# Attention in units of three score banks, with one bank for PV and one shared by projections and transposes of maxima

## What was changed

A unit is now up to three full banks of scores. Per head there are 24 units instead of 40, of 2, 5, 7 and 10 units in the four groups. The partly filled diagonal blocks are packed: two of 256 columns share a bank, and one of 384 shares a bank with one of 128. Scores take 2 x 3 banks, PV one bank, and projections and transposes share the last one. The eight transposes of two groups are made together, twice a head, and reduced in one operation. The running maximum is split by the pieces of a packed bank, and three maxima are kept side by side and folded to two. The copy of the PV bank follows the group's last exponential by one unit instead of three.

```diff
-EBN = 8
-LAG = 5
+EBN = 6
+UNITS = 24
+KV_AT = (0, 5, 7, 12, 14, 17, 19, 22)
+TP_AT = (9, 2)
...
+def group_banks(g):
+    full = lambda c, tri: ("f", [(0, 512, c, 0, tri)])
+    banks = [full(c, False) for i in range(4 * g) for c in (i, 16 + i)]
+    d = 4 * g
+    banks += [full(d, True), full(16 + d, False)]
+    banks.append(("m", [(0, 256, d + 2, 256, True), (256, 256, 18 + d, 256, False)]))
+    for c in (d, 16 + d):
+        banks.append(("s", [(0, 384, c + 1, 128, c == d), (384, 128, c + 3, 384, c == d)]))
+    return banks
...
-    PSS = enter(nc.psum_tensor("pss", [128, 2, 2, 512], F32))
-    PSV = enter(nc.psum_tensor("psv", [128, 2, 512], F32))
+    PSS = enter(nc.psum_tensor("pss", [128, 2, 3, 512], F32))
+    PSV = enter(nc.psum_tensor("psv", [128, 512], F32))
     PSK = enter(nc.psum_tensor("psk", [128, 512], F32))
-    PST = enter(nc.psum_tensor("pst", [128, 1024], BF16))
+    leave(1)
+    PST = enter(nc.psum_tensor("pst", [128, 8, 128], BF16))
...
+    def tp_step(u):
+        if u % UNITS == TP_AT[0] and u < NU:
+            return 2 * (u // UNITS)
+        if u % UNITS == TP_AT[1] and u >= UNITS:
+            return 2 * (u // UNITS) - 1
+        return None
...
         def pv(x):
             e.wait_ge(s_sex, x.u + 1)
-            if x.first and x.grp >= 2:
-                e.wait_ge(s_ys, x.grp - 1)
+            if x.first and x.grp >= 1:
+                e.wait_ge(s_ys, x.grp)
...
-        def transposed_max(grp):
-            e.wait_ge(s_mrg, grp + 1)
+        def transposed_max(n, kevs):
+            e.wait_ge(s_mrg, 2 * n + 2)
+            e.wait_ge(s_kev, kevs)
...
+        kvs, tps = 16, 0
+        for u in range(NU + 3):
             if u < NU:
                 scores(units[u])
-            n = kv_step(u)
-            if n is not None:
-                e.wait_ge(s_kev, n - 8)
-                kv(n, PSK[:, :])
-            if ended(u - LAG) is not None:
-                transposed_max(ended(u - LAG))
+            if kv_step(u) is not None:
+                e.wait_ge(s_kev, kvs - 8)
+                if tps:
+                    e.wait_ge(s_mx, tps)
+                kv(kv_step(u), PSK[:, :])
+                kvs += 1
+            if tp_step(u) is not None:
+                transposed_max(tp_step(u), kvs - 8)
+                tps += 1
             if 2 <= u < NU + 2:
                 pv(units[u - 2])
...
-                e.activation(EB[:, u % EBN, :, 0:x.w], PSS[:, u % 2, :, 0:x.w], AF.Exp,
+                e.activation(EB[:, u % EBN, 0:x.nb, :], PSS[:, u % 2, 0:x.nb, :], AF.Exp,
                              scale=SCALE96).then_inc(s_sex, 1)
-            if ended(u - 3) is not None:
-                ys(ended(u - 3))
+            if ended(u - 1) is not None:
+                ys(ended(u - 1))
...
-        for u in range(NU + LAG + 2):
+        for u in range(NU + 3):
+            if kv_step(u) is not None:
+                kv_out(kv_step(u), PSK[:, :])
+            if tp_step(u) is not None:
+                max_out(tp_step(u))
             if u < NU:
                 e.wait_ge(s_sex, u + 1)
                 running_max(units[u])
             if ended(u) is not None:
                 merge(ended(u))
...
-            if u >= 40 and u % 40 == 38 and u < NU:
-                normalise(u // 40 - 1)
+            if u >= UNITS and u % UNITS == 22 and u < NU:
+                normalise(u // UNITS - 1)
```

More of the change, by code:

```diff
@@ L123, with __init__ @@
 class Unit:
-    def __init__(self, u, h, g, j, chunk, first, final):
-        self.u, self.h, self.g, self.chunk = u, h, g, chunk
+    def __init__(self, u, h, g, banks, first, final):
+        self.u, self.h, self.g, self.first, self.final = u, h, g, first, final
         self.grp = 4 * h + g
[L129 to L132, removed]
+        self.nb = len(banks)
+        self.kinds = [kind for kind, _ in banks]
+        self.segs = [(b,) + seg for b, (_, segs) in enumerate(banks) for seg in segs]
+        self.joined = first and g > 0
+        self.ops = []
+def group_banks(g):
[7 more added lines that the diff above has]
+    return banks
 def attn_units():
@@ L139, in attn_units @@
         for g in range(4):
-            n = 4 * g + 4
+            banks = group_banks(g)
+            n = (2, 5, 7, 10)[g]
+            cut = [min(3 * i, len(banks)) for i in range(n + 1)]
+            if g == 1:
+                cut[4] = 11
             for i in range(n):
-                units.append(Unit(len(units), h, g, i - 4 * g if i >= 4 * g else None, i,
-                                  i == 0, i == n - 1))
-    maxed = 0
+                units.append(Unit(len(units), h, g, banks[cut[i]:cut[i + 1]], i == 0, i == n - 1))
+    taken = 0
     for x in units:
-        x.alone = not (x.first and x.g)
-        maxed += x.alone
-        x.n_max = maxed if x.alone else maxed + 1
+        last_whole = x.g > 0 and x.kinds == ["f"] * 3 and units[x.u + 1].kinds != ["f"] * 3
+        x.full = x.kinds.count("f")
+        x.ones = x.kinds.count("s")
+        if x.full and not x.joined:
+            x.ops.append("copy" if x.first else "join" if units[x.u - 1].joined else "full")
+        if last_whole:
+            x.ops.append("fold")
+        if "m" in x.kinds:
+            x.ops.append("two")
+        if x.ones:
+            x.ops += ["wide", "thin"]
+        taken += len(x.ops)
+        x.n_max = taken
+    for x in units:
+        if x.joined:
+            x.n_max = units[x.u + 1].n_max - len(units[x.u + 1].ops) + 1
     return units
@@ L238, in build_program @@
     leave(2)
-    PSS = enter(nc.psum_tensor("pss", [128, 2, 2, 512], F32))
-    PSV = enter(nc.psum_tensor("psv", [128, 2, 512], F32))
+    PSS = enter(nc.psum_tensor("pss", [128, 2, 3, 512], F32))
+    PSV = enter(nc.psum_tensor("psv", [128, 512], F32))
     PSK = enter(nc.psum_tensor("psk", [128, 512], F32))
-    PST = enter(nc.psum_tensor("pst", [128, 1024], BF16))
-    leave(4)
+    leave(1)
+    PST = enter(nc.psum_tensor("pst", [128, 8, 128], BF16))
+    leave(3)
     xtile = sb("xtile", [128, 4, E], F32)
@@ L267, in build_program @@
     QH = sb("qh", [128, 2, 2048], BF16)
-    EB = sb("eb", [128, EBN, 2, 512], BF16)
-    M = sb("m", [128, 2, 2, 512], BF16)
+    EB = sb("eb", [128, EBN, 3, 512], BF16)
+    M = sb("m", [128, 2, 3, 512], BF16)
     MF = sb("mf", [128, 2, 512], BF16)
@@ L308, in kv_step @@
     def kv_step(u):
-        if u >= NU:
-            return None
[L313 to L316, removed]
+        h, i = u // UNITS, u % UNITS
+        if h >= 14 or i not in KV_AT:
+            return None
+        return 16 * (h // 2 + 1) + 8 * (h % 2) + KV_AT.index(i)
+    def tp_step(u):
[4 more added lines that the diff above has]
+        return None
     def ended(u):
@@ L535, in scores @@
             kt = 2 * ((x.h // 2) % 2) + x.h % 2
[L536 to L542, removed]
+            for b, at, w, chunk, off, tri in x.segs:
+                ins = e.matmul(PSS[:, x.u % 2, b, at:at + w], K[0:112, kt, chunk * 128:chunk * 128 + 128],
+                               QH[0:112, x.h % 2, x.g * 512 + off:x.g * 512 + 512],
+                               start=True, stop=not tri)
+                if tri:
+                    ins = e.matmul(PSS[:, x.u % 2, b, at:at + 128], idb[:], trib[:],
+                                   start=False, stop=True)
             ins.then_inc(s_smm, 1)
@@ L551, in pv @@
                 e.wait_ge(s_kea, 8)
[L552 to L557, removed]
-            ins.then_inc(s_pv, 1)
-        def transposed_max(grp):
-            e.wait_ge(s_mrg, grp + 1)
[L562 to L566, removed]
+            at = 64 * (x.h % 2)
+            for n, (b, col, w, chunk, off, tri) in enumerate(x.segs):
+                ins = e.matmul(PSV[:, off:512], VT[:, (x.h // 2) % 2, chunk, at:at + 128],
+                               EB[:, x.u % EBN, b, col:col + w],
+                               start=(x.first and n == 0), stop=(x.final and n == len(x.segs) - 1))
+            ins.then_inc(s_pv, 1)
+        def transposed_max(n, kevs):
+            e.wait_ge(s_mrg, 2 * n + 2)
+            e.wait_ge(s_kev, kevs)
+            if n:
+                e.wait_ge(s_mx, n)
+            for t in range(8):
+                ins = e.transpose(PST[:, t, :], MF[:, t // 4, (t % 4) * 128:(t % 4 + 1) * 128], idb[:])
             ins.then_inc(s_tp, 1)
@@ L573, in pe_prog @@
             kv(n, PSS[:, n // 2 % 2, n % 2, :])
-        for u in range(NU + LAG):
+        kvs, tps = 16, 0
+        for u in range(NU + 3):
             if u < NU:
                 scores(units[u])
-            n = kv_step(u)
-            if n is not None:
-                e.wait_ge(s_kev, n - 8)
-                kv(n, PSK[:, :])
-            if ended(u - LAG) is not None:
-                transposed_max(ended(u - LAG))
+            if kv_step(u) is not None:
[7 more added lines that the diff above has]
+                tps += 1
             if 2 <= u < NU + 2:
@@ L606, in pe_prog @@
                     e.wait_ge(s_ys, 64)
-                    e.wait_ge(s_mx, 64)
```

(46 more changed lines are left out.)

## The computation

```python
x  = x0                       # (4, 4096, 1024)
xn = layernorm(x)
# attention: 16 heads of 64 + 32 (rope) dimensions, keys and values from a latent of 256
latent = xn @ Wkvd
k_c, v = heads(latent @ Wku), heads(latent @ Wvu)
q, k   = concat([q_c, q_r]), concat([k_c, k_r])
scores = where(causal, q @ k.T / sqrt(96), -inf)
m      = max(scores, -1)
e      = exp(scores - m)
attn   = e / (sum(e, -1) + exp(lobo_log))
y      = (attn @ v) @ Wo
# feed-forward: x -> 4096 -> 1024, piecewise-linear GELU, rounded to multiples of 1/256
out    = x + y + ffn(xn)
```

## Where the time went without the edit

| | before |
|---|---|
| median of three runs | 1517.27 us |
| profiled execution, its own time | 1516.31 us |
| its span (slowest core; cores 1504.0 to 1514.8 us) | 1514.8 us |
| TensorE matmuls busy | 1304.6 us, 86% |
| VectorE busy | 1120.1 us, 74% |
| ScalarE busy | 906.5 us, 60% |
| exponentials on ScalarE | 640, 551.6 us |
| running maxima on VectorE (largest group) | 528, 312.7 us |
| mean granted clock of TensorE on this core | 0.968 |

### Its profile

How to read it: one execution, slowest core, us unless ns; L and a number is a source line. 1 busy time by engine, 2 the same in 40 slices (tenths; PEclk the granted TensorE clock), 3 DMA queues, 4 the chain that set the end, 5 groups by cost and what they waited for, 6 DMA issues and landing times.

```text
span 1514.8 us, 25870 instructions; the slowest of 8 cores (1504.0 to 1514.8 us)
## 1 busy us (share of the span) xinstructions
PE 1304.6 (86%) x6976; PEld 602.8 (40%) x6976; DVE 1120.1 (74%) x1605; ACT 906.5 (60%) x1124; POOL 77.3 (5%) x111
## 2 busy tenths in 40 slices
PE   1499995999998999999999888899899699889964
PEld 0244442444444444444444333344344244334422
DVE  2366743778888888888888776748899799979950
ACT  1143333898888888888988895444445345345410
POOL 2000000000000000000000000110000000000000
PEclk9999997999999999999999999999999799999977
DMA  9975625143424342523324443785556366554633
GB/s 189 230 223 171 200 92 94 30 82 67 82 54 82 54 81 54 95 54 81 68 44 82 85 151 85 132 160 153 136 170 174 112 186 169 163 143 144 163 90 77
DMA packets 109929, 178.07 MB, mean 118 GB/s; under 512 B 44848, under 2 KB 56112, under 8 KB 106960
## 3 DMA queue, kind: packets, MB, share of 16 engines
q1 hardware_dynamic: 93840, 127.85, 30.5%
q0 software_dynamic: 15952, 48.57, 18.7%
HBM read 156.52 MB, written 50.59 MB: 137 GB/s over the span
## 4 chain that ended last, share of the span: by engine, by line
PE 50%; DVE 15%; issue 13%; ACT 11%; DMA 9%; DVEq 1%; ACTq 0%; SPq 0%; POOL 0%; POOLq 0%
PE pss L538 11%; PE ps L628 10%; PE ps L599 10%; ACT eb L696 9%; PE psv L554 8%; DMA out<-xtile 6%; PE ps L614 3%; DVE m L828 2%; PE psp L486 2%; DVE FT L912 2%; DVE FT L911 2%; DVE FT L908 2%; DMA xtile<-x 2%; PE psp L498 1%; PE psk L518 1%
## 5 line engine op out<-in xcount | busy, mean ns | idle before, releaser
L696 ACT ACTIVATE eb<-pss 128x1024 bf16<-128x1024 f32 (+3 forms) x640 | 551.6, 897 | 89.5 <-PE pss L538 52.9
L538 PE MATMUL pss<-qh,k 112*128 112x512 bf16 (+3 forms) x1280 | 355.7, 347 | 50.4 <-ACT eb L696 35.5
L828 DVE TENSOR_TENSOR m<-m,eb 128x1024 bf16<-128x1024 bf16 (+2 forms) x528 | 312.7, 592 | 86.3 <-ACT eb L696 64.6
L554 PE MATMUL psv<-eb,v 128*128 128x512 bf16 (+3 forms) x1280 | 340.8, 347 | 0.2 <-ACT eb L696 0.2
L628 PE MATMUL ps<-W2C,HQ 128*128 128x512 bf16 x1024 | 246.2, 396 | 44.9 <-DVE HQ L916 41.7
L599 PE MATMUL ps<-xg,W1C 128*128 128x512 bf16 x1024 | 235.4, 384 | 0.0
L710 ACT ACTIVATE FT<-ps,b1t 128x512 f32<-128x512 f32 x128 | 86.8, 687 | 215.7 <-PE ps L599 164.7
L538 PEld LDWEIGHTS pss<-qh,k 112*128 112x128 bf16 x1280 | 109.2, 97 | 234.4 <-issue 191.8
L628 PEld LDWEIGHTS ps<-W2C,HQ 128*128 128x128 bf16 x1024 | 102.2, 101 | 179.2 <-issue 68.6
L554 PEld LDWEIGHTS psv<-eb,v 128*128 128x128 bf16 x1280 | 116.8, 97 | 88.5 <-issue 3.5
L599 PEld LDWEIGHTS ps<-xg,W1C 128*128 128x128 bf16 x1024 | 101.6, 99 | 125.2 <-issue 8.1
(11 more groups left out here) (84 smaller groups left out, 1239.6 us busy)
## 6 DMA issues: line engine op xcount, KB each, us to landing
W1C<-w1bf SPq DMA_DIRECT2D x128, 256.0 KB, 3.8
W2C<-w2bf SPq DMA_DIRECT2D x128, 256.0 KB, 2.9
xtile<-x SPq DMA_DIRECT2D x32, 512.0 KB, 5.7
out<-xtile SPq DMA_DIRECT2D x16, 512.0 KB, 6.0
k<-kst SPq DMA_DIRECT2D x16, 512.0 KB, 6.6
r<-rd SPq DMA_DIRECT2D x16, 512.0 KB, 4.9
w1bf<-w POOLq DMA_DIRECT2D x16, 512.0 KB, 5.6
w2bf<-w POOLq DMA_DIRECT2D x16, 512.0 KB, 5.6
```

The source lines that it names most:

```text
L538: ins = e.matmul(PSS[:, x.u % 2, c, 0:x.w], K[0:112, kt, key:key + 128], QH[0:112, x.h % 2, x.g * 512 + x.off:x.g * 512 + 512], start=True ...
L554: ins = e.matmul(PSV[:, x.grp % 2, x.off:512], VT[:, (x.h // 2) % 2, x.chunk + 16 * c, at:at + 128], EB[:, x.u % EBN, c, 0:x.w], start=(x. ...
L696: e.activation(EB[:, u % EBN, :, 0:x.w], PSS[:, u % 2, :, 0:x.w], AF.Exp, scale=SCALE96).then_inc(s_sex, 1)
L828: ins = e.tensor_tensor(m[:, :, x.off:512], m[:, :, x.off:512], eb, ALU.max)
```

## Timing with the edit

Change in run time: +2.2%.

The changed kernel takes 1552.48 us (median of four runs, 1550.2 to 1554.32) against 1518.01 us for the kernel before beside it (median of four): 34.5 us slower, a ratio of 1.0225 with an interval of 1.0208 to 1.0242. One of those four runs of the kernel before took 1554.24 us, in a slow state that the ratio and its interval leave out. In the two profiles, on core 5, the stretch from the first exponential to the last copy of a PV bank grows from 656.7 to 686.5 us, and on the eight cores by 25 to 30 us, so attention holds most of it.

The account below looks back on a forecast made before the run. No engine was full; a loop of scores and exponentials bound attention. Savings of 1.6 to 2.7 and 1.2 us a head, less 1 to 1.5 of waits, left about 2.2, or 35 us over 16 heads: 1482 us, range 1456 to 1510.

Parts of the forecast that it names:

- the term for the boundary of a head: Transposes of maxima just behind VectorE's normalisation: TensorE's wait might go from 1.1 to 2 us; with PV copies 1-1.5 us a head.
- the sum: Attention, per head: ScalarE's and VectorE's savings less waits at PV copies and late transposes, leaving about 2.2 us.
- Longer calls save 1.6 to 2.7 us a head on ScalarE: Exponentials on ScalarE: sixteen calls fewer a head, about 0.1 us felt of each call's fixed time, give 1.6 to 2.7 us.
- VectorE's saving: VectorE in attention: about five fewer maxima and two fewer reductions a head, near 1.2 us.
- One PV bank costs "perhaps 0.2 us of waiting, four times a head": Each group's PV copy follows its last PV after one unit instead of three: perhaps 0.2 us waiting, four times a head.
- The strongest way to the other side: Single-bank copy and late merge stop TensorE and ScalarE 0.7 us beyond savings, 64 times: 1530 us; chance of slower 0.13.

## Afterwards

### Why the prediction was wrong

The prediction was 1482 us, between 1456 and 1510; the kernel took 1552.5 us and became 34.5 us slower.

**The main cause.** VectorE normalises each finished head for 3.64 us just before the last maxima of the next head. In the changed kernel the transposes of those maxima come only two units into the following head, and they need the merged maxima and also the bank that VectorE has to empty of a projection. TensorE stands about 3.9 us for them. PV is queued behind, ScalarE's copy of the PV bank behind that, and TensorE goes on at half its clock for a time: the first copy of each head waits some 6 us. With the normalisation cut to a sixteenth in otherwise the same kernel, these waits fell to 0.8 us, the clock stayed at 1.00, and the kernel took 1479.2 us instead of 1552.5, so 73 us hang on the normalisation. The same cut in the kernel before was worth 23 us (1494.5 us). The normalisation thus costs 50 us more in the changed kernel than before, and without it the change wins 15 us; 50 - 15 is the 35 us of the result. The cut also takes 49 us of work off VectorE in either kernel, so that the place counts is shown by a run with nothing left out: with the transposes moved from two to four units into the head the kernel took 1526.1 us, 26 us less.

**The step that failed** is the term for the boundary of a head: that TensorE, which waited for the merge about 1.1 us a time, might wait 2 us. Together with the copies of the single PV bank it was put at 1 to 1.5 us a head. The place was right, and so was the first link, TensorE waiting for a VectorE that has just normalised; the size was wrong, and what follows from the wait was missing. The wait is 3.9 us. The boundary between the first two heads has no normalisation ahead of it, the later ones have one; by these, the normalisation costs 5.1 us a head (38.4 against 43.5 us), where the kernel before lost 1.3 us (39.8 against 41.1 us), so the change added 3.8 us a head. Three things were missing from the sum.
- VectorE's queue was read up to the merge only. Between the normalisation and the transposes stand the two pieces of a maximum, the merge and the emptying of the projection's bank: 0.56, 0.29, 0.43 and 0.68 us. At one such boundary in the trace TensorE reached the transposes at 735.8 us, 2 us into the normalisation, and could start at 739.87.
- The wait was priced for TensorE alone. Behind it stand PV and the copy, in queues that go in order, and so ScalarE, which had 5 us a head of idle time before, loses 6 us at a stroke. The Trainium skill, "PSUM — Partial Sum Buffer", section "Engine vs sequencer instructions", says that the queues of ScalarE and VectorE are strictly first in, first out and that matmuls start and end in program order. The timeline agrees: PV, free of any dependence on the transposes, starts 0.81 us after them, and the copy 6.30 us after ScalarE's last exponential.
- The clock was taken as given. During a wait of 4.08 us it falls to 0.50 and stays there for 6.8 us, and the transposes, PV and scores that ScalarE waits for take 4.43 us, where the same matmuls take 2.34 us at full clock in the kernel with the short normalisation. The Trainium skill, "TensorE: Matmul & The Clock Gate", section "What's actually happening", gives the same two levels and an idle array as the reason for the lower. The rows agree: TensorE ran nothing from 737 to 739 us, and the granted clock of that stretch is 0.80, on its way from 1.00 to 0.50. The clock is the smaller part: at eight of the fourteen boundaries it is low for 3.4 us only. In the kernel with the transposes two units later, nine heads have the same wait of 2.67 us; those in which the clock then fell for 3.4 us took 42.7 us on average, the others 41.2 us. At 1.5 us for each 3.4 us, the twenty such stretches of the changed kernel would be 30 us, an estimate and rather an upper one: in the changed kernel itself heads with 6.8 us at half clock are only 0.7 us longer than those with 3.4 us.

**Longer calls save 1.6 to 2.7 us a head on ScalarE** held: 0.90 ns a column for 1536 columns in a row against 0.96 ns for 1024 is about 2.4 us over a head's 34,816 columns, or 0.15 us for each of the sixteen calls fewer. VectorE's saving, put near 1.2 us a head, held too: its busy share makes 34.0 us a head before and 32.7 us after. But the sum added these two, though the engines run side by side. The head without a normalisation ahead became 1.4 us quicker, net of the bank below.

**One PV bank costs "perhaps 0.2 us of waiting, four times a head"** was a little too little: alone, in the kernel before, it made the kernel take 1535.7 instead of 1517.6 us, 1.1 us a head against 0.8. If the two simply add, the longer units without it would be worth 2.5 us a head (1.4 + 1.1), a little less than the 2.8 to 3.9 us that the sum began with. The bank is no rival for the main cause, because it stayed in place with the short normalisation, where the time fell by 73 us, though its 18 us are half of the net slowdown; but a single wait row, ScalarE's 98 us at the copies of that bank, reads as if it were.

**A shared bank for projections and transposes** was not priced at all. With the transposes moved from two to four units into the head, their wait fell from 51.7 to 6.6 us in the stretch from 250 to 850 us, but the projection behind them then waited 34 us for VectorE to read the transposes out, and the kernel took 1526.1 us. With that projection and the next moved on as well it took 1524.6 us, and the wait stood at the next transposes, 2.0 us a time. In the head without a normalisation ahead these two waits were 1.5 and 1.0 us, so the shared bank costs something by itself, and a late VectorE the rest. Moving the next requester helped no further while VectorE was late: busy 75% of a head of 43.5 us in the changed kernel, so about 33 us, it would be 85% full in a head of 38.4 us and has little time to catch up.

**The strongest way to the other side**, "the copy of the single bank and the late merge stop TensorE and ScalarE in every group", with 1530 us, named both parts. It was wrong in the spread: the loss sits once a head, not in every group. Its time does not follow from its own numbers either: 0.7 us, 64 times, over what the calls give back is 45 us, which would be 1562 us.

What stays open: on the eight cores of the two profiles the stretch from the first exponential to the last copy grows by 25 to 30 us, and what lies outside it by 0.1 to 21 us, which was not pursued. The share of the half clock in the 73 us was not tried by itself; it is an estimate from heads of two traces.

### What to carry to other kernels

When a change shortens the distance between the place where an engine gives a result and the place where another takes it, add up the whole queue of the giver in that stretch, its longest single instruction first, and then follow the taker's own queue to see who stands behind it. A wait row names the last in such a row of queues: here 98 us stood at ScalarE's copy, and 42 us were left when a normalisation on VectorE, two engines back, was cut. Before fewer buffers or banks are given up for longer instructions, look where the time is taken that these buffers let pass.

### What the runs showed of the hardware

Waits of TensorE of up to 1.6 us left the granted clock at 1.00 between 345 and 870 us of the kernel before. In the changed kernel all fourteen waits of 3.3 to 4.1 us at the heads' boundaries went with a stretch at 0.50, of 3.4 us at eight of them and of 6.8 us at six. Of nine waits of 2.67 us, with the transposes two units later, four were followed by such a stretch of 3.4 us and five were not, and the heads of the four took 1.5 us longer. So the price of a wait did not grow in proportion to its length. And a single exponential's own time is a little more than what it takes in a row: calls of 1454 ns followed each other every 1.38 us, calls of 1026 ns every 0.99 us.
